# Gated cross-attention with experts: value products in pairs in odd slots, expert layers in pairs in even slots

### Which function is being tuned?

```python
# cross-attention, for all 8 batches
Q = heads(layernorm(x) @ W_Q.T); K = heads(ctx @ W_K.T); V = heads(ctx @ W_V.T)
attn = softmax(where(mask, -inf, Q @ K.T / sqrt(8)))
x = x + tanh(g_xattn) * ((attn @ V) @ W_O.T)
# experts: the two best of 8 for each token, weighted with their probabilities
xm = layernorm(x)
p, i = top_k(softmax(xm @ Wg), 2)
y = sum over e of weight_e * (relu(xm @ W1[e] + b1[e]) @ W2[e] + b2[e])
x = x + tanh(g_ffn) * y
```

### What does the change do?

In odd slots TensorE does two value chunks one after the other, in even slots none. The hidden layers move one slot later, from odd to even slots (experts 0 and 1 to slots 12 and 14, expert 2 to slot 0 of the next step, expert 3 to slot 2, and so on); in an even slot the output layer comes first and the hidden layer of the next expert behind it. ScalarE's relu moves with its hidden layer, and no longer waits for the output layer that last read its buffer, since the hidden layer that it waits for is now issued behind that output layer. VectorE's order is unchanged.

```diff
-HIDDEN_SLOTS = {11 + 2 * x: x for x in range(3)}
-LATER_HIDDEN_SLOTS = {2 * x - 5: x for x in range(3, E)}
+HIDDEN_SLOTS = {12 + 2 * x: x for x in range(2)}
+LATER_HIDDEN_SLOTS = {2 * x - 4: x for x in range(2, E)}
 OUT_SLOTS = {14: 0}
 LATER_OUT_SLOTS = {2 * x - 2: x for x in range(1, E)}
@@ TensorE, in the loop over slots
-                        if slot < 4 and c:
+                        if slot % 2 and slot < 4 and c:
+                            values(c, 3, slot - 1)
                             values(c, 3, slot)
-                        if slot >= 4 and b:
+                        if slot % 2 and slot >= 4 and b:
+                            values(b, slot // 4 - 1, slot % 4 - 1)
                             values(b, slot // 4 - 1, slot % 4)
+                        if c and slot in OUT_SLOTS:
+                            expert_out(c, OUT_SLOTS[slot])
+                        if d and slot in LATER_OUT_SLOTS:
+                            expert_out(d, LATER_OUT_SLOTS[slot])
                         if c and slot in HIDDEN_SLOTS:
                             hidden(c, HIDDEN_SLOTS[slot], spare=not a)
                         if d and slot in LATER_HIDDEN_SLOTS:
                             hidden(d, LATER_HIDDEN_SLOTS[slot], spare=not a)
-                        if c and slot in OUT_SLOTS:
-                            expert_out(c, OUT_SLOTS[slot])
-                        if d and slot in LATER_OUT_SLOTS:
-                            expert_out(d, LATER_OUT_SLOTS[slot])
@@ ScalarE, relu
-                if not (n.first and x_ < 4):
-                    act.wait_ge(y_mm, count(n, E, x_ - 3))
```

### Where does the old version spend its time?

One profiled execution on the slowest core, in us unless ns is written; L12 is line 12 of the kernel. 1 busy time (PEld: TensorE's weight loads), 2 busy tenths in 40 slices (PEclk: granted clock), 3 DMA queues, 4 the chain that ended last, 5 costly groups with the idle time before them and its releaser, 6 DMA issues.

```text
span 408.3 us, 8856 instructions
## 1 busy us (share of the span) xinstructions
PE 367.5 (90%) x3057; PEld 218.1 (53%) x3057; DVE 276.1 (68%) x655; ACT 222.3 (54%) x474; POOL 46.7 (11%) x65
## 2 busy tenths in 40 slices
PE   1449989989999999999979999999999999999785
PEld 1236654334455555565535655655556555557775
DVE  5437797887787779777867688768776873232443
ACT  1100036855666656666646666666666666773432
POOL 4330012011201020112011011102100000000000
PEclk9785799999999999999999999999999999999999
DMA  6565063413222122121213031303110000000000
GB/s 185 169 211 152 4 242 111 137 31 111 78 86 68 45 85 78 64 66 54 88 43 109 0 127 50 97 13 110 40 61 2 2 15 3 1 14 2 0 15 13
DMA packets 26775, 28.37 MB, mean 69 GB/s; under 512 B 2472, under 2 KB 21808, under 8 KB 26480
## 3 DMA queue, kind: packets, MB, share of 16 engines
q1 hardware_dynamic: 26736, 27.88, 21.7%
HBM read 17.25 MB, written 10.62 MB: 68 GB/s over the span
## 4 chain that ended last, share of the span: by engine, by line
PE 63%; DVE 22%; issue 8%; DMA 2%; ACT 2%; SPq 1%; DVEq 1%; POOL 1%; ACTq 0%; POOLq 0%
PE bank L607 12%; DVE row_max L923 10%; PE ffn_bank L711 9%; PE ffn_bank L693 8%; PE st_bank L585 6%; PE mx_bank L542 5%; PE mx_bank L693 5%; DVE acc L1030 3%; PE bank L552 3%; PE st_bank L711 2%; DVE xn L909 2%; PE bank L517 2%; PE bank L630 2%; PE bank L507 1%; PE ffn_bank L542 1%
## 5 line engine op out<-in xcount | busy, mean ns | idle before, releaser
L810 ACT ACTIVATE probs<-st_bank 128x512 f32<-128x512 f32 x256 | 139.2, 599 | 50.9 <-PE st_bank L585 50.7
L923 DVE TENSOR_REDUCE row_max<-mx_bank 128x2 f32<-128x1024 f32 x107 | 130.5, 1219 | 26.4 <-PE mx_bank L542 25.7
L607 PE MATMUL bank<-probs,v_sb 128*32 128x256 f32 x1024 | 81.8, 391 | 0.3 <-ACT att_sb L817 0.3
L711 PEld LDWEIGHTS ffn_bank<-w_sb,h_sb 128*128 128x128 f32 x400 | 48.4, 191 | 23.4 <-issue 13.2
L711 PE MATMUL ffn_bank<-w_sb,h_sb 128*128 128x128 f32 x400 | 57.5, 287 | 2.3 <-DVE acc L1030 2.0
L848 ACT ACTIVATE h_sb<-ffn_bank,b_sb 128x256 f32<-128x256 f32 x86 | 36.1, 471 | 33.7 <-PE ffn_bank L693 33.7
L585 PE MATMUL st_bank<-q_stack,k_stack 50*128 50x256 bf16 x512 | 52.5, 274 | 1.2 <-ACT probs L810 0.7
L542 PE MATMUL mx_bank<-k_stack,q_stack 48*128 48x512 bf16 x214 | 42.3, 390 | 11.2 <-DVE row_max L923 5.9
L693 PE MATMUL ffn_bank<-xn2T,w_sb 128*128 128x256 f32 x172 | 48.6, 405 | 0.0
L442 POOL TENSOR_TENSOR rstd<-var_eps,minus_half 128x2 f32<-128x2 f32 x16 | 11.2, 701 | 264.5 <-DVE var_eps L902 250.4
L693 PEld LDWEIGHTS ffn_bank<-xn2T,w_sb 128*128 128x128 f32 x172 | 29.1, 189 | 19.9 <-issue 17.7
(11 more groups left out here) (95 smaller groups left out, 348.2 us busy)
## 6 DMA issues: line engine op xcount, KB each, us to landing
k_stack<-k_scratch SPq DMA_DIRECT2D x32, 192.0 KB
k_scratch<-k_parts SPq DMA_DIRECT2D x8, 384.0 KB, 2.5
q_stack<-q_scratch SPq DMA_DIRECT2D x32, 96.0 KB
ctx_sb<-in_ctxT SPq DMA_DIRECT2D x8, 256.0 KB, 2.7
k_scratch<-k_parts SPq DMA_DIRECT2D x8, 256.0 KB, 2.9
w_sb<-in_w SPq DMA_DIRECT2D x2, 1024.0 KB
q_scratch<-q_parts SPq DMA_DIRECT2D x8, 192.0 KB, 2.5
mask_sb<-in_mask SPq DMA_DIRECT2D x8, 128.0 KB, 5.0
```

Of the source, the lines that this page charges most:

```text
L607: mm = pe.matmul(av_bank[VW * jj:VW * (jj + 1), (g % 2) * S:(g % 2 + 1) * S], v_sb[b.par][:, ch, 4 * g + jj, :], probs[:, g % 2, unit, jj ...
L711: mm = pe.matmul(target[:, k * P:(k + 1) * P], h_sb[:, x_ % 4, ch, t * P:(t + 1) * P], w2_sb[:, x_, ch, :], start=(ch == 0), stop=(ch == H ...
L810: act.activation(probs[:, g % 2, u % 4, j, :], st_bank[:, j, :], ACT.Exp, scale=SCALE).then_inc(probs_ready, 1)
L923: dve.tensor_reduce(row_max[:, qt, :, i], source[:, :, :], AX_X, ALU.max).then_inc(mx_read, 1)
```

### What were the times without the change?

| | |
|---|---|
| time, median of 3 runs | 411.81 us (411.3 to 412.67) |
| the profiled execution: span | 408.3 us |
| TensorE busy | 367.5 us (90%) |
| VectorE busy | 276.1 us (68%) |
| ScalarE busy | 222.3 us (54%) |
| GpSimd busy | 46.7 us (11%) |
| TensorE busy, 120 to 160 us | 39.22 of 40 us |
| TensorE busy, 360 to 408 us | 40.45 of 48 us |
| granted TensorE clock, 80 us to the end | 1.00 |

### What did the forecast say?

The prediction took TensorE to bound the steady part (busy 39.2 of 40 us). Its terms, -14 for joints, +22, +3 and +6 for waits, summed to +17 us, giving 428 us, range 415 to 440, with slower at 0.87.

### What happened to the run time?

The kernel now needs 10.7% more time.

The kernel took 456.73 us (454.13 to 457.33), against 411.62 us before (411.3 to 412.67): ratio 1.1075, 95% interval 1.1038 to 1.1113. It became 11% slower.

A forecast was written before the change was run, and what follows sets the result against it.

The forecast's parts named there:

- The joints, -14 us: TensorE's changes between kinds of products: pairing like ones saves 0.3 us per two slots, 8 times in about 6 full steps.
- Waits for adds and row maxima, +22 us: Output products opening an expert pair come too early for VectorE's adds; maximum products lose too: 1.1 us, 4 times in 5 steps.
- The relu ahead of the exponentials, +3 us: ScalarE's bias and relu (0.84 us) delay the exponentials of a short odd slot, holding back the next scores: +3 us.
- The last steps, +6 us: In the last two steps each output layer directly follows its hidden layer: about 0.9 us bare, for some 6 experts.
- The strongest way to end faster: Small products in odd slots and VectorE's slack hide most waits, only joints count: about 404 us; chance of faster 0.09.

### Why was the prediction right in its direction and too small in its size?

The main cause of the 45 us is the order of the two expert layers in an even slot. With the output layer first, it stands 0.3 us behind a maximum product that is released at the same moment as the 1.25 us of adds that the output layer needs, and the hidden layer, whose relu holds up the next exponentials on ScalarE and, in the last steps, the next output layer, comes 1 us later than it could. Putting the hidden layer first and changing nothing else brought 456.7 us back to 415.9 us, with no wait for adds or for the relu left.

The prediction forecast slower, 428 us in a range of 415 to 440; measured were 456.7 us. Its waits were the right mechanism, but its sum priced each wait at its own length and had no term for TensorE's clock. The sum gave +17 us and the profiled span grew by 46.9 us. Of the 30 us between them about 17 are the missing clock, 8 are waits that were sized too small, and 4 are joints that were sized too large. Term by term:

- *The clock, not in the sum at all.* This is the step that failed most. The mean granted clock from 193.88 to 246.84 us was 0.87, where the same step before had 1.00; behind a wait a hidden layer took 1.91 us instead of 1.03 (line below). Shorter pairs alone would have taken about 1.6 x 6 = 9.6 us off TensorE's busy time, yet it grew by 7.2 us, which puts the half clock at about 17 us, an estimate. With the waits filled by dummy products, 27 us of half clock went from the full steps (34 to 7 us, by their lengths and granted clocks), and they became 10.6 us shorter.
- *The joints, -14 us.* The mechanism held, the size was too large. Two value chunks in a row took 1.0 us instead of 2 x 0.57, as was forecast. But an output and a hidden layer together took 1.83 to 1.96 us in a full step, not 1.76, and with the hidden layer first a full step had 1.6 us less busy time of TensorE, not 8 x 0.3 = 2.4 us. Before the change many expert products already had a product of their own kind behind them (a projection or a transpose), so they had less of a joint to lose: a hidden layer with such a neighbour took 0.97 us to the next start, one without 1.06. The Trainium skill, page "TensorEngine Tiling (Array Packing)", section Key Properties, says that a change of the tiling mode drains TensorE; the pair of value chunks (1.0 against 1.14 us) agrees with that, though no run here shows the drain by itself.
- *Waits for adds and row maxima, +22 us.* The total came out, in part by luck: 13.5 and 9.6 us more, 23.1 in all. The 22 us were counted from early output layers alone, 1.1 us at four places a step; they waited 0.86 us at three, and in slot 6, behind the long key projection of slot 5, nothing waited. The row maxima, named without a price of their own, made up the rest.
- *The relu ahead of the exponentials, +3 us.* Undersized: the scores wait 8.1 us more.
- *The last steps, +6 us.* Undersized: the wait for the relu, 0.9 us at most, came 10 times instead of the six that were counted (8.2 us in all). The last two stretches grew by 4.2 and 11.1 us, for waits of scores and adds stood there too, and part of the last stretch ran at half clock (mean 0.90).

```profile
199.39 1.91 PE L693 MATMUL ffn_bank<-xn2T,w_sb 128*128 128x256 f32 x4
```

In one full step (147.38 to 193.88 us) the parts are: waits 5.3 us instead of 0.9 (+4.4), joints -1.6, half clock +1.4 (busy 41.1 us against 39.8 with the hidden layer first), together +4.2 us; measured 46.5 against 42.4 us.

The strongest way to end faster, that slack hides the waits so that only the joints count, failed even in the better order: with the hidden layer first the maximum products still waited 15.3 us instead of 5.9, and the kernel stayed 0.6% slower than before. Moving the value chunks alone, with the expert layers left where they were, made it 1.3% slower (418.3 us). The relu's dropped wait has no part in the loss, since the kernel with the hidden layer first (415.9 us) dropped it too.

### What carries over to other kernels?

When like products are put together to save joints, look at what each product stood behind: a chunk between a product and the result it needs is free cover for the other engine's work. Here, pairing the value chunks alone took 3.3 us off TensorE's busy time and added 11.7 us of waits. Inside such a pair, issue first the product whose result another engine has to work on, and last the one that waits for another engine: here that order alone was worth 40.8 us of 456.7. Price waits on an engine that is nearly full with what they do to its clock as well: here that added an estimated 13 to 17 us to the waits' own 39.

### What did the runs show of the hardware?

Short waits close together were enough to halve TensorE's clock (its levels are 1.2 and 2.4 GHz). From 158 to 163 us after the change TensorE waited for 0.47, 1.19 and 0.86 us and was busy for 2.6 of 5.0 us; from 164 to 168 us the mean granted clock was 0.57. Over the whole step, 147.38 to 193.88 us, it was 0.96. With the waits filled, 44.3 of 44.7 us busy, it was 1.00, as before the change (41.4 of 42.4 us busy). The length of one wait does not decide it: the kernel before waited once for 2.59 us and its clock stayed at 1.00 from 187.03 to 232.37 us, while after the change a wait of 2.69 us, the third cluster of waits in its step, was followed by a clock of 0.50 from 224 to 228 us.

```profile
210.75 0.39 PE L542 MATMUL mx_bank<-k_stack,q_stack 48*128 48x512 bf16 x2 [2.59 <-DVE row_max L923]
```

The Trainium skill, page "TensorE: Matmul & The Clock Gate", section "A second HAM failure mode: psum-queue depth-cycling", tells of a kernel whose short, frequent idle moments between groups of products make the clock swing. There TensorE cycles through its output banks, here it waits for other engines; the swing in this trace agrees.

The halved clock cost nearly its full worth. In the four stretches in which filling the waits brought the clock from 0.92 to 0.96 up to 1.00, about 21 us of half clock went, by their lengths and granted clocks; at half speed these lose at most 10.5 us, and 9.8 us came back. This takes the dummy products as free, since they stood in the place of waits.

Every kernel here stops once at some place between 205 and 221 us: VectorE stood for 3.0 to 3.8 us in which the trace shows nothing that it waited for (3.4 us before the change, 3.2 after). Before and after the change TensorE's maximum product then waited 2.6 and 2.7 us for the row maximum, which makes the longest of these waits. What causes the stop is open.
